# A tuned attention and two-layer kernel on one core: two of the first layer's four deviation steps, and what hangs on them, moved to later rounds

### What is the reference?

```python
x = L0_attn_x
x = x + _L0_attn_ref(_layernorm(x, axis=-1), Wq, Wk, Wv, Wo)     # 16 heads of 8, causal
x = x + _L0_ffn_ref(_layernorm(x, axis=-1), ...)
...
def _layernorm(x, axis=-1, eps=1e-05):
    m = jnp.mean(x, axis=axis, keepdims=True)
    v = jnp.var(x, axis=axis, keepdims=True)
    return (x - m) / jnp.sqrt(v + eps)
...
def _layer(x, wqkv, qs, ksc, wo, lg, lb, w1, b1, w2, b2):        # inside _L0_ffn_ref, twice
    h = shift_token(x)                       # second half of the channels from the row before
    q, k, v = jnp.split(h @ wqkv, 3, axis=-1)                    # 8 heads of 64
    q = l2norm(q) * qs
    k = l2norm(k) * ksc
    q, k = rotary_xpos(q, k)
    x = x + local_attention(q, k, v) @ wo                        # windows of 64, one back
    h = layer norm of shift_token(x), times lg, plus lb
    a, g = jnp.split(h @ w1 + b1, 2, axis=-1)
    return x + (a * gelu(g)) @ w2 + b2
```

### What does the change do?

Nothing is computed in another way. GpSimd takes the deviations of the third block after tile 3 in place of tile 0, and those of the fourth after tile 7 in place of tile 2. The scaling of the third block's tables comes after tiles 5 and 6 (before: 4 and 5), that of the fourth after 9 and 10 (before: 8 and 9). ScalarE normalises the second block inside round 0 in place of ahead of it, the third in round 5 (before: 3) and the fourth in round 9 (before: 5). The turns of blocks 1, 2 and 3 come in rounds 2, 6 and 10 (before: 1, 5 and 9), as they already do in the second layer. Closing step 11 on TensorE, and ScalarE's copy that belongs to it, come after the first projection and the first square of round 0.

```diff
         def step(t):
-            if t in (0, 2):
-                inverse_deviation(t // 2 + 2)
-            if t in (4, 5, 8, 9):
-                scale(t // 4 + 1, t % 2)
+            if t in (3, 7):
+                inverse_deviation(t // 4 + 2)
+            if t in (5, 6, 9, 10):
+                scale(t // 4 + 1, (t - 1) % 2)
...
     def turns_x(i):
 
-        return i // TPB + 1 if i % TPB == (2 if prior else 1) and i // TPB + 1 < NB else 0
+        return i // TPB + 1 if i % TPB == 2 and i // TPB + 1 < NB else 0
...
         def turn_x(b):
             if b >= 1:
-                pe.wait_ge(s_vc, TPB * (b - 1) + (1 if prior else 0))
+                pe.wait_ge(s_vc, TPB * (b - 1) + 1)
...
         if close:
             close_step(10)
-            close_step(11)
             pe.wait_ge(close["first"], 16)
             pe.wait_ge(close["zeroed"], 4)
         for i in range(ROUNDS):
             if i < T:
                 project(i, 0)
+            if close and i == 0:
+                close_step(11)
...
         if close:
             copy_turned(9)
-            copy_turned(10)
-            layer_norm(1)
             act.wait_ge(close["picked"], 4)
         for i in range(ROUNDS):
             if i < T:
                 square(i, 0)
+            if close and i == 0:
+                copy_turned(10)
...
-            if close and i in (3, 5):
-                layer_norm(i // 2 + 1)
+            if close and i in (0, 5, 9):
+                layer_norm(i // TPB + 1)
```

### What did one profiled run look like?

How to read it: one execution, slowest core, us unless ns; L and a number is a source line. 1 busy time by engine, 2 the same in 40 slices (tenths; PEclk the granted TensorE clock), 3 DMA queues, 4 the chain that set the end, 5 groups by cost and what they waited for, 6 DMA issues and landing times. The chain is left out here.

```text
span 867.0 us, 20142 instructions
## 1 busy us (share of the span) xinstructions
PE 791.0 (91%) x7712; PEld 425.5 (49%) x7712; DVE 656.2 (76%) x1310; ACT 588.8 (68%) x1324; POOL 328.3 (38%) x288
## 2 busy tenths in 40 slices
PE   5768899999999999999989779999999899999987
PEld 2324444443343333233327446766666466666754
DVE  5768989999999999999604667777655667787543
ACT  4662467777886888888994367767653577776641
POOL 4420000000000000000002899999654998898231
PEclk9985889999998999999999999999999999999999
DMA  6000000000000000000005111212220011111101
GB/s 197 1 1 2 2 2 3 2 3 2 1 2 1 2 2 2 1 3 2 2 1 213 56 38 33 45 35 45 56 96 1 13 42 39 42 39 40 31 20 37
DMA packets 26532, 24.96 MB, mean 29 GB/s; under 512 B 12443, under 2 KB 19909, under 8 KB 26181
## 3 DMA queue, kind: packets, MB, share of 16 engines
q1 hardware_dynamic: 26436, 23.67, 10.0%
HBM read 12.13 MB, written 1.05 MB: 15 GB/s over the span
## 5 line engine op out<-in xcount | busy, mean ns | idle before, releaser
L704 DVE TENSOR_REDUCE max_part<-ps 128x1 f32<-128x512 f32 (+3 forms) x640 | 342.2, 602 | 15.4 <-PE ps L581 7.0
L660 ACT ACTIVATE probs<-ps 128x512 f32<-128x512 f32 (+3 forms) x640 | 290.0, 557 | 68.8 <-PE ps L597 34.9
L581 PE MATMUL ps<-k_stack,q_stack 48*128 48x512 bf16 (+3 forms) x640 | 161.2, 366 | 4.4 <-DVE max_part L704 1.9
L597 PE MATMUL ps<-q_stack,k_stack 50*128 50x512 bf16 (+3 forms) x640 | 157.4, 360 | 5.2 <-DMA q_stack<-max_rows 4.4
L612 PE MATMUL ps<-probs,v_rows 128*32 128x512 f32 (+3 forms) x1280 | 152.6, 549 | 2.4 <-ACT early L666 1.2
L687 POOL CAST max_high<-max_neg 128x16 bf16<-128x16 f32 x16 | 3.2, 198 | 356.5 <-DVE max_neg L711 356.5
L1512 POOL TENSOR_TENSOR norms<-norms,minus_half 128x16 f32<-128x16 f32 x32 | 93.8, 2931 | 2.7
L581 PEld LDWEIGHTS ps<-k_stack,q_stack 48*128 48x128 bf16 x640 | 49.1, 96 | 86.9 <-DVE max_part L704 43.2
L597 PEld LDWEIGHTS ps<-q_stack,k_stack 50*128 50x128 bf16 x640 | 45.5, 94 | 85.8 <-ACT probs L660 48.1
L1588 DVE TENSOR_TENSOR early<-ps,xpos_tab 128x512 f32<-128x512 f32 x64 | 41.5, 687 | 54.3 <-PE ps L1159 49.2
L1504 POOL TENSOR_TENSOR early<-early 128x1024 f32<-128x1024 f32 x32 | 75.6, 2362 | 13.7 <-DVE early L1575 13.7
(11 more groups left out here) (123 smaller groups left out, 1312.2 us busy)
## 6 DMA issues: line engine op xcount, KB each, us to landing
v_shifted<-v_l SPq DMA_DIRECT2D x62, 130.0 KB, 2.3
early<-in_rope SPq DMA_DIRECT2D x4, 512.0 KB, 7.5
xpos_tab<-in_xpos SPq DMA_DIRECT2D x2, 1024.0 KB, 6.3
wqkv<-in_wqkv SPq DMA_DIRECT2D x2, 768.0 KB, 7.6
xpos_tab<-in_xpos SPq DMA_DIRECT2D x2, 768.0 KB, 9.7
x_rows<-in_x SPq DMA_DIRECT2D x4, 256.0 KB, 3.7
q_stack<-max_rows SPq DMA_DIRECT2D x64, 2.0 KB
early<-xa SPq DMA_DIRECT2D x32, 32.0 KB
```

The costliest lines, as they stand in the source:

```text
L581: mm = pe.matmul(dst, qs[own(par), pair, t // TPB, t % TPB * P:(t % TPB + 1) * P], ks[own(par), pair, c, 0:keys], start=True, stop=not diag)
L597: mm = pe.matmul(dst, ks[own_with_max(par), pair, kt // TPB, kt % TPB * P:(kt % TPB + 1) * P], qs[own_with_max(par), pair, q, off:BLK], st ...
L660: act.activation(probs[:, s % DEPTH, j // 2, par, 0:BLK - off], ps[:, plan.slot_bank[plan.score_slot[s][j]], 0:BLK - off], ACT.Exp, scale= ...
L704: dve.tensor_reduce(mpart[:, t % 2, 2 * par + pair % 2, c:c + 1], ps[:, plan.unit_bank[n], 0:width(n)], X_AXIS, ALU.max).then_inc(s_smr, 1)
```

### What were the times without the change?

| what | value |
|---|---|
| time, median of 3 runs | 869.82 us (868.48 to 872.29) |
| profiled execution: its time, its span | 868.75 us, 867.0 us |
| busy: TensorE (PE), VectorE (DVE), ScalarE (ACT), GpSimd (POOL) | 791.0, 656.2, 588.8, 328.3 us |
| granted TensorE clock, mean over the span | 0.97 |

### What happened to the run time?

New time over old: 0.9951, so close to no change.

| | before | after |
|---|---|---|
| time, median | 869.4 us (868.48 to 872.29, 7 runs) | 865.15 us (864.38 to 866.31, 7 runs) |
| ratio after to before | | 0.9951 (95% interval 0.9933 to 0.9968) |
| span of the profiled execution | 867.0 us | 863.4 us |
| busy TensorE, VectorE, ScalarE, GpSimd | 791.0, 656.2, 588.8, 328.3 us | 790.4, 656.0, 588.2, 328.0 us |

The account below looks back on a forecast made before the run. GpSimd was taken to bound rounds 0 to 5, TensorE later rounds. Savings of 2.0, 2.0 and 0.7 us (4.7), less costs of 0.3, 0.4 and 0.5 us, gave net 3.5 to 4 us: 866.0 us, range 863.8 to 868.8.

Parts of the forecast that it names:

- What bounds the start: Rounds 0 to 5, first layer: GpSimd bounds the kernel; TensorE's turn of the fourth tile waited 2.34 us for it.
- The two deviation steps: GpSimd's path before round 5: third and fourth blocks' deviations leave it, saving 2.0 us each, the second an estimate.
- The round-0 part: Round 0: second block's normalising and a closing step no longer stand ahead; first rotation starts about 0.7 us earlier.
- The third block's deviations delay tile 4: Tile 4, after the moved deviations: perhaps 0.3 us of wait comes back.
- The fourth block's normalising in round 9: Round 9, on a ScalarE with some room: the normalising landing there costs 0.4 us.
- GpSimd too late at tile 10: Tile 10: GpSimd ended 0.25 us before TensorE's turn; TensorE gains more than GpSimd, so 0.5 us of wait.
- The later scalings: Later, TensorE-bound rounds: scalings moved there, no saving counted; 1.3 us pushed past tile 10 counted only in the slower case.
- The sum: Whole kernel: 4.7 us saved before round 5, some coming back; net gain 3.5 to 4 us, 866.0 us.
- The way to slower: Late rounds: deviations, normalising and scaling exposed whole cost about 7 us against 4.7 saved, 872.1 us; chance of slower 0.04.

### Why the prediction held in the sum, and which of its steps did not

Tiles are counted from 0, so the fourth is tile 3. The lead of a tile is how much earlier TensorE turns (transposes) it than in the kernel before, counted from GpSimd's first fill of the layers, which stands ahead of all that was changed.

The main cause of the outcome (865.15 us after 869.4): two deviation steps of GpSimd left its unbroken chain over the first four tiles, and the blocks' turns, moved one round later, let that gain through, together with the table scalings, moved one tile later (about 1.1 us of it by an estimate, as said below). From its first sum to its product of tile 3 GpSimd took 32.94 to 32.98 us in every trace with the two steps there and 28.59 to 28.61 us in every one without. With only the deviation steps put back, the fourth tile's turn waited 2.58 us for GpSimd again and the first layer kept 1.11 of its 3.56 us. With only the round-0 part put back (closing step 11, its copy and the second block's normalising ahead of round 0 again) it kept 3.04 us.

- **What bounds the start.** The prediction said that GpSimd bounds rounds 0 to 5, by a wait of 2.34 us of TensorE for the fourth tile. Shown: without the two steps, and with the earlier start of round 0, that turn comes 4.50 us earlier and waits for nothing.
- **The two deviation steps, forecast 4.0 us.** Measured with them alone moved: 4.33 us at the fourth tile, 2.17 for each. The forecast took the shift of the next sum, 2.01 us from the modelled end of the product. From start to start, product and next sum lie 3.91 us apart with a step between them and 1.86 without, 2.05 us less. A further 0.13 us goes behind the sum: the next instruction starts 2.44 us after it where a step stood ahead of it, and 2.31 where the product did.
- **The round-0 part, forecast 0.7 us.** Measured 0.52 us, with it alone undone; GpSimd's first sum comes 0.50 us earlier. Mechanism right, forecast a third too high.
- **The third block's deviations delay tile 4, forecast 0.3 us.** Nothing in the change: the lead is 4.50 us at tile 3 and 4.60 at tile 4. It was close: GpSimd's product of tile 4 ended at 522.76 us and the turn came at 522.81. With the round-0 part put back, and GpSimd so 0.5 us later, that turn waited 0.20 us. The delay is there, and the earlier start hid it.
- **The fourth block's normalising in round 9, forecast 0.4 us.** Nothing in the change (4.33 us at tile 7, 4.30 at tile 9). This step fails by leaving out the later turns of the blocks. With the deviations moved and the turns left where they were, TensorE waited 1.49 us in round 5 and 1.54 us in round 9 for ScalarE's normalising, and 4.33 us of lead fell to 1.12. With the turns a round later, as in the change, these two waits were gone. The prediction priced the normalising against ScalarE's idle time; what counted was who needed its result in the same round.
- **GpSimd too late at tile 10, forecast 0.5 us.** Right in place and cause, low in size: 0.74 us from tile 9 to tile 12 (4.30 to 3.56). With the late scaling left out nothing was lost there; with one scaling of 1.28 us more the lead fell by another 1.31 us. The 0.25 us that the prediction has between the end of that product and its turn in the kernel before is 0.09 by the timeline, where the turn starts at 580.09 us and not at the chain's 580.25.
- **The later scalings, no saving in the forecast.** With both the deviations and the turns moved, and the scalings one tile later, the first layer kept 3.04 us, against 1.12 for the deviations alone and 0.59 for the turns alone. The later scalings leave three multiplications in place of four ahead of tile 10, and one more there cost 1.30 us of lead at tile 10. By an estimate from these runs they save about 1.1 us: of the 3.25 us of lead at tile 10 in the run that kept 3.04, 1.95 would be left. They were not moved alone, so this stays open.
- **The sum, forecast 3.5 to 4 us, 866.0 us.** 3.56 us in the first layer and 3.6 us between the two spans. That it holds is in part luck, as its errors cancel: two costs of 0.7 us together did not come, against a lead of 4.50 us at the fourth tile where the forecast has 4.7, 0.24 us more lost at tile 10, and 0.26 us lost at tile 5 (4.60 to 4.34), for which the sum has no term. There the third block's turn now stands between the turns of tiles 4 and 5. The median fell by 4.25 us; the interval of the ratio (2.8 to 5.8 us) holds both.
- **The way to slower, 872.1 us.** It supposed that about 7 us of moved work are exposed whole. Of that, 0.74 us came out, what GpSimd could not place by tile 12. The scaling that goes behind tile 10 stands there as a cost; by the estimate above it is a saving.

That TensorE bounds the later rounds was true before the change. After it, it holds up to tile 9: from tile 4 to tile 9 none of TensorE's turns waits (the lead is 4.34 us at tile 5 and 4.30 at tile 9). From tile 10 on GpSimd counts as well: it waits for nobody from the first tile's sum to that of tile 15. The two are close: taking four times 1.08 us off GpSimd left 3.97 us of lead at the end, 0.41 more. What stands right ahead of tile 10 is a step of the same kind, four instructions for the deviations of the feed-forward part, from 566.68 to 568.65 us, which the change did not move.

### What carries over to other kernels?

Small serial steps that stand between the tiles of a starting pipeline cost their whole length there (here 4.33 us for two), and little later on, as long as their engine still has room: count that room to the end of the stage, since the same steps may make their engine the next bound. A step that is moved later drags along what needs its result; move its consumers later too, or the wait comes back as another engine's (here 1.49 and 1.54 us). And try the parts of a change singly and together: here moving the deviations gave 1.12 us in the first layer and the later turns 0.59, but both with the scalings one tile later 3.04. The scalings were not moved alone, so how much of the 3.04 is theirs is an estimate only.

### What did the runs show of the hardware?

**The granted clock falls for some microseconds, mostly in stages that no kernel changed.** With the deviations alone moved, TensorE in the second layer ran at half clock after a wait of 2.12 us for VectorE. The windows of that run (stretch, length, busy time and count of each engine, granted clock, DMA share, GB/s):

```profile
844.00:845.00 1.00, 1.00 (x2) 0.50 (x3) 0.40 (x1) 0.00 (x0) 1.00 (x2) 0.62 0.90 259
845.00:846.00 1.00, 1.00 (x2) 0.34 (x1) 0.00 (x0) 0.00 (x0) 1.00 (x1) 0.50 0.01 3
846.00:847.00 1.00, 1.00 (x2) 0.34 (x1) 0.00 (x0) 0.00 (x0) 0.92 (x2) 0.50 0.00 0
...
848.00:849.00 1.00, 1.00 (x11) 1.00 (x11) 0.75 (x1) 0.05 (x1) 0.92 (x2) 1.00 0.00 0
```

Four products there took 3.43 us. In the kernel before the same four came after a wait of 2.11 us, at full clock, and took 1.95 us:

```profile
842.27 1.95 PE L1260 MATMUL ps<-early,w 128*128 128x512 f32 x4 [2.11 <-DVE hidden L1650]
```

The two levels, 0.50 and 1.00, are 1.2 and 2.4 GHz. The Trainium skill, page "TensorE: Matmul & The Clock Gate", "What's actually happening", names these two states and says that how busy the array has been decides between them; the trace agrees on the levels (0.50 and 1.00 here). The same run also had a mean of 0.72 from 310 to 316 us, in the first attention. The four products took 1.48 us longer, of the 1.66 us that the part behind the first layer was longer in that execution. For executions without a trace it is not shown where they lost time; runs of the kernel before lay between 866.45 and 874.17 us. The first layer is not free of it: from 480 to 490 us the mean clock was 0.83 in the kernel before, with the deviations put back and with the late scaling left out, and 1.00 in the other five. GpSimd's stretch to the product of tile 3 did not move with it (32.98 us in the kernel before at 0.83, 32.94 with the turns alone moved at 1.00). A gain of 0.1 to 0.4% is better read from the changed stretch itself, from one instruction to another in the same trace.

**Four tiny dependent steps on GpSimd cost more than they are busy.** A deviation step is busy for 0.23 + 1.04 + 0.20 + 0.24 = 1.71 us on 128x4 values, and moving it away shortened the chain by 2.17 us. In the kernel before the first of the four starts at 490.74 us; the other three, and the instruction behind the next sum as the last row:

```profile
491.06 1.04 POOL L865 TENSOR_TENSOR rstd<-rstd,minus_half 128x4 f32<-128x4 f32 x1
492.17 0.20 POOL L867 TENSOR_TENSOR shifted_mean<-mean_var,rstd 128x4 f32<-128x4 f32 x1
492.46 0.24 POOL L869 TENSOR_SCALAR shifted_mean<-shifted_mean 128x4 f32<-128x4 f32 x1
...
495.10 0.25 POOL L1508 TENSOR_SCALAR norms<-norms 128x16 f32<-128x16 f32 x1
```

Most of the rest is gaps of 0.07 to 0.09 us ahead of each of the four; 0.13 us lies behind the next sum. The program makes each of the four wait for the one before. The Trainium skill, page "GPSIMD Engine Reference", "2.1 Instruction dispatch", asks for a wait on the producer's semaphore where a GpSimd instruction reads partitions that a different one of its cores wrote in the instruction before. No run here left the waits out, so what they cost by themselves is not shown.
